# A two-layer graph kernel with bf16 key parts in its gathered rows, a ring of edge tiles, chunked norms and last stage, and node norm and plan tables made in one program

## What was changed

- Keys are stored in the gathered row as three bf16 parts (their sum is the float32 key) of together 192 float32 words, beside the 128 float32 values: a row has 320 words, not 256. In attention three bf16 matmuls of 256 columns per pair of steps take the place of one float32 matmul of 128 columns per step. The node tables split the keys on ScalarE and GpSimd, with eight slots for output, not four.
- The neighbour sums gather each edge tile once (1,568 gathers, the end padded) into a ring of 128 slots; the matmul picks its slot by a number from a table. ScalarE counts what landed and loads the indices; VectorE makes selectors one group ahead.
- The second layer's combination and the second norm are one stage in chunks of 7 blocks; its input stays in SBUF for the last stage. The last stage works in chunks of 7 and groups of up to 4 blocks.
- The first norm (loads of x on SyncE, statistics on VectorE, square roots and scaling on ScalarE) is done inside the plan; the plan also makes a table of tile indices. The tables index_tab, dst_tab and gate_tab have the partition as their first axis, not the batch.

```diff
+KEY_W = SPLITS * D // 2
+SRC_W = KEY_W + D
+SLOTS = 8
 NEG = -1.0e30
+RING = 128
+TILE_BATCHES = -(-EDGE_TILES // BATCH)
+SPREAD = BLOCKS - 1
...
+            def measure(r):
+                dve.wait_ge(rows_in[r], 32 if r == rounds - 1 else 16)
+                for b in range(r * per, (r + 1) * per):
+                    dve.bn_stats(stats[:, b, :], acc[:, b, 0:D]).then_inc(measured, 1)
...
+            def norm_part(r):
+
+                if r % 4 == 1 and r > 4:
+                    factors(r // 4 - 1)
+                measure(r)
+                if r % 4 == 3 or r == rounds - 1:
+                    variance(r // 4)
...
+                norm_part(c)
+            for r in range(CHUNKS, rounds):
+                norm_part(r)
+            factors(len(spans) - 1)
...
+            dve.tensor_copy(tile_f[:, :, :], edges[:, :, 0, :]).then_inc(tiles_cast, 1)
+            for c in range(CHUNKS):
+                dve.wait_ge(tile_turned, c + 1)
+                if c >= 2:
+                    dve.wait_ge(tile_stored[c % 2], 16 * (c // 2))
+                dve.tensor_copy(tile_col[:, c % 2, :], tile_ps[c % 2][:, :]).then_inc(tile_copied, 1)
...
-                sp.dma_start(C.index_tab[bs, :, :].rearrange("b p j -> p b j"),
-                             col_i[:, c % 2, :].rearrange("p (b j) -> p b j", j=BATCH)).then_inc(done, 16)
-                sp.dma_start(C.dst_tab[bs, :, :].rearrange("b p j -> p b j"),
-                             col_f[:, c % 2, :].rearrange("p (b j) -> p b j", j=BATCH)).then_inc(done, 16)
-                for f in range(3):
-                    sp.dma_start(C.gate_tab[bs, :, f, :].rearrange("b p j -> p b j"),
-                                 gf[:, c % 2, f, :].rearrange("p (b j) -> p b j", j=BATCH)).then_inc(done, 16)
+                sp.dma_start(C.index_tab[:, bs, :], col_i[:, c % 2, :].rearrange("p (b j) -> p b j", j=BATCH)
+                             ).then_inc(done, 16)
+                sp.dma_start(C.dst_tab[:, bs, :], col_f[:, c % 2, :].rearrange("p (b j) -> p b j", j=BATCH)
+                             ).then_inc(done, 16)
+                sp.dma_start(C.gate_tab[:, :, bs, :], gf[:, c % 2, :, :].rearrange("p f (b j) -> p f b j", j=BATCH)
+                             ).then_inc(done, 16)
             sp.wait_ge(last_ready, 1)
...
+                a = acc[:, chunk(r), 0:D]
+                pool.tensor_tensor(a, a, own[:, r % 4, :, :], ALU.add).then_inc(added, 1)
...
-            tgt = other if skip else acc
-            with dve.Fori(0, BLOCKS // per) as r:
-                dve.wait_ge(loaded, 32)
-                part = tgt[:, bass.ds(r * per, per), 0:D]
-                if skip:
...
+            def measure(r):
+                dve.wait_ge(rows_in[r], 32 if r == rounds - 1 else 16)
+                if last:
                     dve.wait_ge(added, r + 1)
-                for i in range(per):
-                    dve.bn_stats(stats[:, bass.ds(r * per + i, 1), :].rearrange("p a s -> p (a s)"),
-                                 tgt[:, bass.ds(r * per + i, 1), 0:D].rearrange("p a d -> p (a d)")
-                                 ).then_inc(counted, 1)
-            dve.wait_ge(counted, BLOCKS)
...
-            for r in range(BLOCKS // per):
-                rs = slice(r * per, (r + 1) * per)
-                dve.tensor_tensor(acc[:, rs, 0:D], tgt[:, rs, 0:D], mv[:, rs, 0:1].to_broadcast([P, per, D]),
-                                  ALU.subtract).then_inc(centred, 1)
-                dve.wait_ge(centred, r + 1)
-                dve.tensor_tensor(acc[:, rs, 0:D], acc[:, rs, 0:D],
-                                  rstd[:, rs].unsqueeze(2).to_broadcast([P, per, D]), ALU.mult).then_inc(scaled, 1)
...
+            if last:
+                dve.tensor_scalar(inv[:, :], acc[:, 0:BLOCKS, D], 1e-16, None, ALU.add).then_inc(inverted, 1)
+                dve.wait_ge(inverted, 1)
+                dve.reciprocal(inv[:, :], inv[:, :]).then_inc(inverted, 1)
+                dve.wait_ge(inverted, 2)
+                scale(0)
+                scale(1)
+            for n, (r0, r1) in enumerate(spans):
+                for r in range(r0, r1):
+                    measure(r)
+                    if last and r + 2 < rounds:
+                        scale(r + 2)
+                    if n and r == r0:
+                        factors(n - 1)
+                variance(n)
+            factors(len(spans) - 1)
...
+                for r in range(r0, r1):
+                    for b in range(r * per, (r + 1) * per):
+                        row_out = act.activation(acc[:, b, 0:D], skip[:, b, :], ACT.Relu, scale=rstd[:, b:b + 1],
+                                                 bias=shift[:, b:b + 1])
+                    row_out.then_inc(clipped, 1)
...
+            def split_key(pair, at):
+
+                pool.wait_ge(key_high, pair + 1)
+                waits(pool, key_low, pair)
+                pool.tensor_tensor(key_rest[:, :, :], out[:, at:at + 2, KEY], key_part(at, 0), ALU.subtract
+                                   ).then_inc(key_left, 1)
+                pool.wait_ge(key_middle, pair + 1)
+                pool.tensor_tensor(key_part(at, 2), key_rest[:, :, :], key_part(at, 1), ALU.subtract
+                                   ).then_inc(key_low, 1)
...
+            def high(pair, i, at):
+                act.wait_ge(biased, i + 4)
+                act.activation(key_part(at, 0), out[:, at:at + 2, KEY], ACT.Copy).then_inc(key_high, 1)
+
+            def middle(pair, at):
+                act.wait_ge(key_left, pair + 1)
+                act.activation(key_part(at, 1), key_rest[:, :, :], ACT.Copy).then_inc(key_middle, 1)
...
-        got = K.sb("got", [P, GPB, GROUP, 2, D])
+        got = K.sb("got", [P, GPB, GROUP, SRC_W])
...
-                    sp.dma_start(index[:, par, :], C.index_tab[bass.ds(k, 1), :, :]
-                                 .rearrange("b p j -> (b p) j")).then_inc(index_in[par], 16)
                     sp.dma_start(blk_q[0:1, par, :], C.block_tab[bass.ds(k, 1), 0, :]).then_inc(index_in[par], 16)
+                    sp.dma_start(index[:, par, :], C.index_tab[:, bass.ds(k, 1), :]
+                             .rearrange("p b j -> p (b j)")).then_inc(index_in[par], 16)
...
-                        for j in range(GROUP):
+                        for j in range(0, GROUP, 2):
+
                             pe.wait_ge(got_in[g * GROUP + j], k * 16 + 16)
-                            last_mm = pe.matmul(z_ps[g % 2][:, j, 0:D], C.ident[:, :], got[:, g, j, 0, :],
-                                                start=False, stop=True, skip_group_check=True)
+                            pe.wait_ge(got_in[g * GROUP + j + 1], k * 16 + 16)
+                            for s in range(SPLITS):
+                                last_mm = pe.matmul(z_ps[g % 2][:, j:j + 2, 0:D], C.ident_b[:, :],
+                                                    got[:, g, j:j + 2, s * D // 2:(s + 1) * D // 2].bitcast(BF16),
+                                                    start=False, stop=s == SPLITS - 1, skip_group_check=True)
                         last_mm.then_inc(z_ready, 1)
...
-        got = K.sb("got", [P, GPB, GROUP, AW])
+        got = K.sb("got", [P, RING, AW])
...
+            def emit(k, i):
+                pool.wait_ge(index_in[i % 2], (k - i % 2) * 8 + 16)
                 for g in range(GPB):
-
-                    wait_alone(pool, pair_summed, k * (BATCH // 2) + (g * GROUP - BATCH + GROUP) // 2, passed)
+                    waits(pool, landed, k * BATCH + (g * GROUP + GROUP - BATCH))
+
+                    wait_alone(pool, pair_summed, k * (BATCH // 2) + (g * GROUP + GROUP + SPREAD + 1 - RING) // 2, passed)
                     for j in range(GROUP):
                         n = g * GROUP + j
                         pool.indirect_dma_start(
-                            got[:, g, j, 0:D], None, C.h_tab,
-                            bass.IndirectOffsetOnAxis(ap=index[:, par, n:n + 1], axis=0)).then_inc(got_in[n], 16)
-            batches(pool, emit)
+                            got[:, i * BATCH + n, 0:D], None, C.h_tab,
+                            bass.IndirectOffsetOnAxis(ap=index[:, i % 2, n:n + 1], axis=0)).then_inc(got_in[n], 16)
+            turn = RING // BATCH
+            for i in range(turn):
+                emit(i, i)
+            with pool.Fori(1, TILE_BATCHES // turn) as lap:
...
+            def emit(k0, par, more):
+                k = k0 + par
+                for n in range(BATCH):
+
+                    act.wait_ge(got_in[n], k * 16 + 16)
+                    act.sem_inc(landed, 1)
+                if more:
+                    load_index(k + 2, par)
...
+                wait_alone(pe, tabs_in[par], k0 * 16 + 32, passed)
                 for g in range(GPB):
-                    pe.wait_ge(sel_ready, k * GPB + (g + 1))
+                    slot = fetch_values(pe, blk[:, par, 1, :], g * GROUP, 0, (RING - 1) * AW)
+                    last = g * GROUP + GROUP - 1
```

(190 more changed lines are left out.)

424 lines of the change are left out of this document (264 added, 160 removed).

## The program it belongs to

```python
def segment_softmax(e, idx, num_segments):
    m = jax.ops.segment_max(e, idx, num_segments=num_segments)
    m = jnp.where(jnp.isfinite(m), m, 0.0)
    ex = jnp.exp(e - m[idx])
    s = jax.ops.segment_sum(ex, idx, num_segments=num_segments)
    return ex / (s[idx] + 1e-16)
...
for l in range(Wv_w.shape[0]):                       # L0: two attention layers
    xj = x[src]; xi = x[dst]                         # rf = rel_emb[edge_type]
    attn_in = jnp.concatenate([xj, rf, xi], axis=-1)
    h = leaky_relu(attn_in @ A1_w[l] + A1_b[l], negative_slope=0.2)
    e = h @ A2_w[l] + A2_b[l]
    alpha = segment_softmax(e, dst, n)
    gate = sigmoid(edge_conf * G_w[l] + G_b[l])
    base_msg = (xj @ Wv_w[l] + Wv_b[l]) * rf
    agg = segment_sum((alpha * gate)[:, None] * base_msg, dst, num_segments=n)
    x = relu(agg + x @ W0_w[l] + W0_b[l])
...
# L1: mean over the neighbours, then one linear layer
h = x + neigh_sum / maximum(deg, 1.0)[:, None]
return relu(h @ W + b)
...
h = maximum(layernorm(x), 0.0); x = x + L0(h)
h = maximum(layernorm(x), 0.0); x = x + L1(h)
```

## Where the time went without the edit

| what | us |
|---|---|
| median of three runs | 7610.72 |
| profiled execution: its own time | 7606.68 |
| profiled execution: span | 7604.8 |
| PE busy | 5816.0 (76%) |
| DVE busy | 4953.3 (65%) |
| POOL busy | 4756.8 (63%) |
| ACT busy | 3888.9 (51%) |
| first attention layer, about | 395 to 2690 |
| second attention layer, about | 2890 to 5180 |
| neighbour sums, about | 5350 to 7447 |

### One profiled run, no edit

How to read it: one execution, slowest core, us unless ns; L and a number is a source line. 1 busy time by engine, 2 the same in 40 slices (tenths; PEclk the granted TensorE clock), 3 DMA queues, 4 the chain that set the end, 5 groups by cost and what they waited for, 6 DMA issues and landing times. The chain is left out here.

```text
span 7604.8 us, 193645 instructions
## 1 busy us (share of the span) xinstructions
PE 5816.0 (76%) x46725; PEld 4891.0 (64%) x46725; DVE 4953.3 (65%) x19172; ACT 3888.9 (51%) x16071; POOL 4756.8 (63%) x5032
## 2 busy tenths in 40 slices
PE   1589999999999958999999999991455555555554
PEld 0278888888888827888888888881333333333332
DVE  3877878777877777787878787776333333333334
ACT  0368888888888835888888888883000000000002
POOL 0077676666676606777667677660677777777771
PEclk9999999999999979999999999995555555555556
DMA  5354444444444435444444444443211111111113
GB/s 127 97 156 150 146 146 149 149 147 145 149 149 148 131 114 155 150 147 146 149 149 148 145 150 149 148 146 102 78 53 53 53 53 53 53 53 53 53 53 110
DMA packets 650004, 895.06 MB, mean 118 GB/s; under 512 B 319407, under 2 KB 448343, under 8 KB 649943
## 3 DMA queue, kind: packets, MB, share of 16 engines
q0 software_dynamic: 214032, 548.99, 24.2%
q1 hardware_dynamic: 435911, 345.37, 15.4%
HBM read 824.77 MB, written 68.91 MB: 118 GB/s over the span
## 5 line engine op out<-in xcount | busy, mean ns | idle before, releaser
L930 POOL DMA_INDIRECT a_got<-source_tab,a_index x3328 | 3159.3, 949 | 1333.6 <-issue 947.6
L968 PE MATMUL a_z_ps<-rel_tabs,a_hot 128*128 128x256 bf16 x16640 | 2372.6, 273 | 58.5 <-DVE a_hot L1082 41.0
L1327 PE MATMUL s_sum_ps<-s_got,s_sel 128*128 128x129 f32 x3328 | 1148.8, 478 | 1117.6 <-DVE s_sel L1343 911.9
L1309 POOL DMA_INDIRECT s_got<-h_tab,s_index x1664 | 1579.2, 949 | 509.1 <-issue 495.6
L1327 PEld LDWEIGHTS s_sum_ps<-s_got,s_sel 128*128 128x128 f32 x3328 | 800.3, 318 | 1466.2 <-DVE acc L1353 705.5
L968 PEld LDWEIGHTS a_z_ps<-rel_tabs,a_hot 128*128 128x128 bf16 x16640 | 1457.4, 98 | 244.3 <-issue 70.1
L1353 DVE TENSOR_TENSOR acc<-acc,s_sum_ps 128x129 f32 x1664 | 482.3, 290 | 1324.4 <-PE s_sum_ps L1327 1205.4
L1102 DVE SCALAR_TENSOR_TENSOR acc<-acc,a_shrink,a_sum_ps 128x129 f32 x3328 | 1148.2, 345 | 182.8 <-PE a_sum_ps L951 22.5
L1110 DVE SCALAR_TENSOR_TENSOR a_unread<-a_z_ps,a_bend 128x128 bf16<-128x128 f32 x3328 | 813.4, 284 | 578.8 <-PE a_z_ps L977 574.6
L1057 ACT ACTIVATE a_unread<-a_z_ps 128x128 bf16<-128x128 f32 x3328 | 871.1, 267 | 581.5 <-PE a_z_ps L977 551.7
L1419 ACT ACTIVATE f_x_now<-acc 128x128 f32<-128x128 f32 x1 | 0.3, 309 | 2178.1 <-DVE acc L1444 2178.1
(11 more groups left out here) (195 smaller groups left out, 4244.3 us busy)
## 6 DMA issues: line engine op xcount, KB each, us to landing
a_row_sb<-row_tab SPq DMA_DIRECT2D x418, 512.0 KB
a_got<-source_tab,a_index POOLq DMA_INDIRECT x3328
s_got<-h_tab,s_index POOLq DMA_INDIRECT x1664, 2.5
source_tab<-n_out SPq DMA_DIRECT2D x196, 128.0 KB, 1.7
own_tab<-n_out SPq DMA_DIRECT2D x196, 64.0 KB, 1.5
m_own<-own_tab SPq DMA_DIRECT2D x28, 448.0 KB, 3.6
a_gate<-gate_tab SPq DMA_DIRECT2D x416, 8.0 KB
skip_tab<-l_other SPq DMA_DIRECT2D x1, 6272.0 KB, 23.6
```

The costliest lines, as they stand in the source:

```text
L930: pool.indirect_dma_start(got[:, g, j, :, :].rearrange("p f d -> p (f d)"), None, C.source_tab, bass.IndirectOffsetOnAxis(ap=index[:, par, ...
L968: pe.matmul(z_ps[g % 2][:, j, :], hot[:, g // 2, pack, g % 2 * GROUP + j, :], C.rel_tabs[:, n, :, :].rearrange("p f d -> p (f d)"), start= ...
L1309: pool.indirect_dma_start(got[:, g, j, 0:D], None, C.h_tab, bass.IndirectOffsetOnAxis(ap=index[:, par, n:n + 1], axis=0)).then_inc(got_in[ ...
L1327: mm = pe.matmul(sum_ps[j // 2][:, j % 2, 0:AW], sel[:, g % 2, j, :], got[:, g, j, :], start=True, stop=True)
```

## Timing with the edit

The kernel now needs 4.6% less time.

The kernel after takes 7259.33 us (median of four runs, 7253.65 to 7262.37) against 7611.94 us before (median of four runs): a ratio of 0.9536 with a 95% interval of 0.952 to 0.9553, so 353 us less. The forecast was 7065 us, with 6970 to 7220 as its range. The profiled execution has a span of 7260.2 us, 344.6 us less than before.

The account below looks back on a forecast made before the run. The prediction took attention to be bound by PE and the neighbour sums by POOL; gains of 190 + 120 + 70 + 90 + 90 less 15 made 545 us, giving 7065 us, between 6970 and 7220.

Parts of the forecast that it names:

- Key matmuls: Attention: three bf16 matmuls per two steps take 214 ns a step, not 277; 63 ns over 3328 steps, about 210 us, counted 190.
- Gathers begin to show in attention: Attention: POOL's gathers take 1.23 us a step against a period of 1.36 us, so about 210 us is counted as 190.
- Neighbour sums: Neighbour sums, bound by POOL at 1.25 us a gather: 1568 gathers instead of 1664 remove 96, a gain of 120 us.
- Last stage: Last stage: chunks end loading, DVE and storing one after the other, and the bare store at the end; gain 90 us.
- Plan and norm: First norm moved inside the plan: most of its 92 us vanish, less statistics and new tile table on DVE; gain 70 us.
- second norm: Combine and second norm together in chunks: lose loading, DVE and storing one after the other; gain 90 us.
- node tables: Node tables: key splits on ACT and POOL beside a full DVE cost 15 us.
- The way to the other side: Attention: wider rows and partition-wise table loads land gathers late; step grows 0.2 us, 670 us in all, about 7750 us; slower 0.04.

## Afterwards

### Why the prediction was wrong

The main cause of the measured 353 us, its largest single share, is attention's shorter key matmuls, 129 us between the two traces: with the float32 keys put back alone the kernel took 7357.75 us, 98 us more, of which attention lost 137 us and the node tables won back 37. The rest is the four stages around it, read from the two traces and not put back one by one: 83 us at the second combination and norm, 67 us at plan and first norm, 50 us at the last stage, 45 us at the neighbour sums. The direction was right; three sizes were too large, by 176 us in all, which is nearly the whole distance from 7065 to 7259 us.

**Key matmuls, forecast 63 ns a step, 190 us; measured 129 us.** The size of the matmuls themselves was right: records of the float32 form start 112 ns apart, two to a step, those of the bf16 form 109 ns apart, one and a half to a step, which is 60 ns a step less, 201 us. What failed is the step that took every nanosecond off PE for one off the period. Once in each batch TensorE waits for messages that ScalarE scales with the batch's softmax weights, and it covers that chain with the matmuls of four steps. These got about 4 x 60 = 240 ns shorter, and the wait grew from 0.78 to 1.07 us a batch in the 1200 us read; over both layers it is 171.4 us before and 225.3 after, 54 of the 72 us between 201 and 129. TensorE's idle time ahead of the relation, query, key and sum matmuls grew by 63 us in all, from 240.7 to 304.0; the last 9 us stay open. With the float32 keys put back the wait was 0.82 us a batch. That this wait is on the path was shown by letting VectorE take the weights just before its last four adds instead of behind them: attention fell from 4467 to 4407 us with no work removed, and with one gather in 16 left out besides, from 4465 to 4259 us.

**Gathers begin to show in attention: not in this kernel.** The forecast saw 1.23 us of gathers beside a step of 1.29 us and took 20 us off for it. With one gather in 16 left out attention lost only 3 us; the time came back as a wait for free slots. The gathers bound it only 50 to 60 us further down: both with the third key matmul left out (4414 us) and with the weights taken earlier (4407 us) attention stopped where the gathers run back to back. There they took 1.30 us a step, not 1.23, as one kept GpSimd for 993 to 995 ns and not for 948. So even without the wait the gathers leave a gain of 182 to 189 us: the 190 us would have come out near the forecast, but at the gathers' limit and not at TensorE's.

**Neighbour sums, forecast 120 us; measured 45 us.** The bound was named rightly: GpSimd's gathers fill the stage before and after, 1.25 us each and (1562.7 + 479.2)/1568 = 1.30 us each. The count was right too, 96 gathers fewer. The step that failed is that a gather would keep its 949 ns. A gather that begins 0.05 to 0.5 us into a selector instruction of VectorE is held and ends about 0.8 us after it; from 5600 to 6400 us that befell 89 gathers, and in the whole stage a gather takes 997 ns in the mean, 75 us in all. VectorE now makes the selectors a group ahead; that this is why they meet more gathers than before was not tried. With the selectors left out after the first two batches the gather took 943 ns and the stage 1960.7 instead of 2043.2 us.

The page SBUF — State Buffer of the Trainium skill, section "Who interferes with whom", says that a VectorE instruction with two inputs in SBUF contends with a GpSimd instruction that reads SBUF. The trace agrees: the selector instruction reads two SBUF tiles, the gather reads its indices from SBUF, and it took up to 1.45 us where it began inside one, 0.94 or 0.95 where it did not.

**Last stage, forecast 90 us; measured 50 us.** The forecast counted loads and stores that overlap and did not cost TensorE in the new order: that term was put at nothing. TensorE's matmuls fill the stage, 94.4 of 105.6 us. Counted from the start of each matmul to that of the next, 38.5 us are float32 matmuls of up to 512 columns on one partition that now add the bias, which VectorE added before; 36.5 are the products and 19.4 the transposes. The granted clock is 0.50 (the 1.2 GHz level) up to 7195 us, after the neighbour sums, through which it was 0.50 too, and 1.00 in the 20 us from 7215. The kernel before also came out of its neighbour sums at 0.50, but was at 0.98 in the 20 us after its first 3.74 us of matmuls; why the clock stayed at 0.50 for longer here stays open. This is read from the traces and was not tried by a run of its own.

**Plan and norm, second norm: held; node tables: under-priced.** 66.5 us against 70, 83 against 90, and 27 us lost against 15. The plan ends with ScalarE alone scaling the last rows (18.56 of 20 us busy), so part of the norm still shows. The key split was priced as the extra of ScalarE and GpSimd beside a full VectorE; with the float32 keys put back the two node stages took 255.4 us, against 292.3 with the parts and 264.8 in the kernel before, so the split costs 37 us, and the rest of the change there gave 9 back.

**The way to the other side**, wider rows that land too late, did not come: TensorE's idle time ahead of the key matmuls from 800 to 2000 us is 0.0 us, and with the third key matmul left out attention still got faster with the same rows.

### What to carry to other kernels

A chain that crosses engines once per batch (here PSUM to VectorE to ScalarE to TensorE) is paid for by the work that TensorE does meanwhile; shorten that work and the chain shows, so look at the one wait of the pipeline whose count is that of the batches, and move the chain's first instruction ahead of work that nobody waits for at that moment. Where gathers set the pace, count how often VectorE's instructions on SBUF meet a gather's start, not only how many gathers there are. When a bias or another small term is moved to TensorE, give it a term of its own in the forecast, and price it at either level of the clock: here the bias was 38.5 us of a stage that ran at 0.50 for long.

### What the runs showed of the hardware

- A gather of 128 rows keeps GpSimd for 0.94 to 0.95 us and leaves about 0.30 us to the next, with rows of 512 bytes as with rows of 1280, unless a VectorE instruction holds it.
- In attention, 1000 to 1800 us of the kernel after, gathers that began inside VectorE's bf16 compare (a_hot, SBUF to SBUF) took 1.00 us in the mean (159) and up to 1.17, those inside the adds with a PSUM input 0.945 us (209). Of the kinds met often here, only instructions with all operands in SBUF hold a gather.
- A gather that began ahead of a selector instruction did not visibly lengthen it: 695 ns in the mean (76 of them), against 693 ns where the gather began inside.
- The busy time of a group of matmuls is not its share of TensorE: the bf16 form of 256 columns has 142 ns of busy time for one, and one starts each 109 ns.
